# Second self attention: output product from rounded halves, weighted values split by ScalarE and VectorE, one copy of the transposed weights by ScalarE

**Profiler page.** One profiled execution on the slowest core, in us unless ns is written; L12 is line 12 of the kernel. 1 busy time (PEld: TensorE's weight loads), 2 busy tenths in 40 slices (PEclk: granted clock), 3 DMA queues, 4 the chain that ended last, 5 costly groups with the idle time before them and its releaser, 6 DMA issues. The chain is left out here.

```text
span 1659.3 us, 32375 instructions
## 1 busy us (share of the span) xinstructions
PE 1588.3 (96%) x11462; PEld 1318.4 (79%) x11462; DVE 1098.3 (66%) x2530; ACT 789.5 (48%) x2229; POOL 540.4 (33%) x589
## 2 busy tenths in 40 slices
PE   7999899999999999999999998999999899988997
PEld 6877677888888888888888877999988777655775
DVE  5466577666776766777766664455665488847796
ACT  2355345445454454545545441365512577753532
POOL 1022233433433333343343342445350134345100
PEclk9999999999999999999999998999999999998998
DMA  3000120000000000000002002577420000020000
GB/s 106 26 35 1 57 76 12 11 10 10 10 0 10 10 10 10 10 10 0 10 10 68 1 1 90 176 238 233 160 59 22 26 1 1 2 62 1 1 23 23
DMA packets 48807, 67.44 MB, mean 41 GB/s; under 512 B 11826, under 2 KB 42770, under 8 KB 46034
## 3 DMA queue, kind: packets, MB, share of 16 engines
q1 hardware_dynamic: 47186, 62.66, 11.8%
q0 software_dynamic: 1536, 3.67, 0.7%
HBM read 57.02 MB, written 9.31 MB: 40 GB/s over the span
## 5 line engine op out<-in xcount | busy, mean ns | idle before, releaser
L736 POOL TENSOR_TENSOR l0x_p_even<-l0x_p_even,l0x_inv 112x488 f32<-112x488 f32 x128 | 124.2, 1002 | 318.2 <-DVE l0x_inv L848 318.2
L980 ACT ACTIVATE l0x_p_even<-l0x_p_even,l0x_low 112x488 f32<-112x488 f32 x128 | 88.5, 694 | 146.6 <-DVE l0x_low L838 146.6
L825 DVE TENSOR_TENSOR l0x_kT_lo<-l0x_proj_ps,l0x_kT_hi 128x488 fp32r<-128x488 f32 x128 | 83.8, 665 | 73.0 <-ACT l0x_kT_hi L970 73.0
L736 POOL TENSOR_TENSOR l0f_x<-l0f_x,l0x_inv 112x488 f32<-112x488 f32 x90 | 88.3, 1008 | 104.7 <-DVE l0x_inv L848 104.7
L1133 PE MATMUL l0x_oT_ps<-l0x_pT,l0x_v 122*64 122x112 f32 x2048 | 115.3, 267 | 1.3 <-DVE l0x_pT L844 1.3
L1133 PEld LDWEIGHTS l0x_oT_ps<-l0x_pT,l0x_v 122*64 122x64 f32 x2048 | 101.3, 140 | 16.3 <-issue 11.0
L1095 PE MATMUL l0x_proj_ps<-l0x_wkv_hi,l0x_kvT_hi 128*122 128x512 f32 x256 | 105.8, 413 | 1.5 <-DVE l0x_kvT_lo L807 1.4
L980 ACT ACTIVATE l0f_x<-l0f_x,l0x_low 112x488 f32<-112x488 f32 x90 | 62.3, 693 | 92.0 <-DVE l0x_low L838 92.0
L1086 PE MATMUL l0x_proj_ps<-l0x_kvT_hi,l0x_wkv_hi 128*128 128x488 f32 x256 | 104.6, 408 | 0.0
L1097 PE MATMUL l0x_proj_ps<-l0x_wkv_hi,l0x_kvT_lo 128*122 128x512 f32 x256 | 101.1, 395 | 0.0
L1096 PE MATMUL l0x_proj_ps<-l0x_wkv_lo,l0x_kvT_hi 128*122 128x512 f32 x256 | 100.9, 394 | 0.0
(11 more groups left out here) (431 smaller groups left out, 4447.4 us busy)
## 6 DMA issues: line engine op xcount, KB each, us to landing
l0f_w<-in_l0f_w SPq DMA_DIRECT2D x21, 1024.0 KB, 4.7
l0x_c_rows<-in_ctx SPq DMA_DIRECT2D x16, 375.0 KB
l1x_gram_context<-in_ctx SPq DMA_DIRECT2D x10, 375.0 KB
sorted_x<-l0f_x SPq DMA_DIRECT2D x1, 2816.0 KB, 15.2
l0f_xs<-sorted_x SPq DMA_DIRECT2D x21, 128.0 KB, 2.4
sorted_y<-l0f_z SPq DMA_DIRECT2D x21, 128.0 KB, 2.4
l0f_w<-in_ctx SPq DMA_DIRECT2D x6, 375.0 KB
l0x_wkv<-in_l0x_wkv SPq DMA_DIRECT2D x2, 1024.0 KB, 9.3
```

The source lines that it names most:

```text
L736: nc.gpsimd.tensor_tensor(p_of(j, a, last), p_of(j, a, last), inv[:, j % 2, a:a + 1].broadcast_to([S, KEYS]), ALU.mult).then_inc(pn_ready, 1)
L825: nc.vector.tensor_tensor(kT_lo[:, i, :], proj_ps[:, K_BANK[i], 0:KEYS], kT_hi[:, i, :].bitcast(F32), ALU.subtract).then_inc(k_lo_ready, 1)
L980: nc.scalar.activation(p_of(j, a, last), p_of(j, a, last), ACT.Exp, scale=-1.0, bias=low[:, h:h + 1], accum_out=total[:, h:h + 1]).then_in ...
```

**Timings so far.**

- time, median of 3 runs: 1658.57 us (1656.12 to 1659.95)
- profiled execution, its own time: 1661.18 us
- profiled execution, span of the trace: 1659.3 us
- mean granted TensorE clock: 0.985 of full speed
- busy over the span: PE 96%, PEld 79%, DVE 66%, ACT 48%, POOL 33%

**Computes.**

```python
xn = layer_norm(x, gamma)
q = (xn @ Wq).reshape(B, S, HEADS, DIM_HEAD).transpose(0, 2, 1, 3) * SCALE
k, v = jnp.split(x @ Wkv, 2, axis=-1)
sim = jnp.einsum('bhid,bjd->bhij', q, k)
attn = jax.nn.softmax(jnp.where(j_idx > i_idx, neg, sim), axis=-1)
out = jnp.einsum('bhij,bjd->bhid', attn, v)
out = out.transpose(0, 2, 1, 3).reshape(B, S, HEADS * DIM_HEAD)
return out @ Wo          # Wo is 1024 x 256
```

**Modification.**

- The product with `wo` takes three rounded (F32R) products for each chunk of 128 rows, high by high, high by low and low by high, in place of one in full precision.
- ScalarE's copy of the weighted values now writes their rounded half, `oT_hi`; VectorE subtracts it from PSUM to make `oT_lo`, and the product waits for that.
- ScalarE copies the transposed weights of the second half of the heads; VectorE keeps the first.
- `wo` is loaded during the projections, into rows that are free; ScalarE rounds it and GpSimd makes the low half, at the start of the loop.
- The semaphores of the block before are cleared.

```diff
 # vector
+                def split_o(b, k):
+                    dve.wait_ge(o_ready, 2 * b + k + 1)
+                    nc.vector.tensor_tensor(oT_lo[:, 4 * k:4 * k + 4].rearrange("p h s -> p (h s)"), o_ps[:, k, 0:4 * S],
+                                            oT_hi[:, b % 2, 4 * k:4 * k + 4].rearrange("p h s -> p (h s)").bitcast(F32),
+                                            ALU.subtract).then_inc(o_lo_ready, 1)
-                copy_pT(0, 0)
-                copy_pT(0, 1)
+                copy_pT_low(0)
                 invert_sums(dve, 1, 0)
                 for b in range(B):
+                    split_o(b, 0)
                     if b + 2 < B:
                         mask_scores(dve, b + 2, 0, p[b % 2])
                     if b + 1 < B:
                         invert_sums(dve, b + 1, 1)
+                    split_o(b, 1)
                     if b + 2 < B:
                         mask_scores(dve, b + 2, 1, p[b % 2])
                         find_shift(dve, b + 2, 0, p[b % 2])
                     if b + 1 < B:
-                        copy_pT(b + 1, 0)
+                        copy_pT_low(b + 1)
                     if b + 2 < B:
                         find_shift(dve, b + 2, 1, p[b % 2])
-                    if b + 1 < B:
-                        copy_pT(b + 1, 1)
 # scalar
+                def copy_pT_high(b):
+                    act.wait_ge(pT_done, 2 * b + 2)
+                    since(act, o_done, 2 * (b - 1) + 2)
+                    nc.scalar.activation(pT[:, HALF:H, :].rearrange("p (a h) s -> p a (h s)", a=2),
+                                         score_ps[0:S, 2:4, 0:4 * S], ACT.Copy).then_inc(pT_high_ready, 1)
                 for b in range(-1, B - 1):
                     if b + 2 < B:
-                        exp(act, b + 2, range(0, 8), p[b % 2])
+                        exp(act, b + 2, range(0, 4), p[b % 2])
+                    copy_pT_high(b + 1)
+                    if b + 2 < B:
+                        exp(act, b + 2, range(4, 8), p[b % 2])
                         exp(act, b + 2, range(8, 12), p[b % 2])
+                    if b == -1:
+                        for k in range(2):
+                            chunks = slice(4 * k, 4 * k + 4)
+                            nc.scalar.activation(wo_hi[:, chunks], wo_in[:, chunks], ACT.Copy).then_inc(wo_hi_ready, 1)
                     copy_o(b + 1, 0)
                     if b + 2 < B:
                         exp(act, b + 2, range(12, 16), p[b % 2])
 ...
 # gpsimd, ahead of the normalising of sequence 1
+                    if b == 1:
+                        for k in range(2):
+                            chunks = slice(4 * k, 4 * k + 4)
+                            pool.wait_ge(wo_hi_ready, k + 1)
+                            nc.gpsimd.tensor_tensor(wo_lo[:, chunks], wo_in[:, chunks], wo_hi[:, chunks].bitcast(F32),
+                                                    ALU.subtract).then_inc(wo_lo_ready, 1)
 # tensor, project_out
-                    if b == 0 and k == 0:
-                        pe.wait_ge(wo_w, 16)
-                    pe.wait_ge(o_ready, 2 * b + k + 1)
+                    if b == 0:
+                        pe.wait_ge(wo_lo_ready, k + 1)
+                    pe.wait_ge(o_lo_ready, 2 * b + k + 1)
 ...
-                        done = nc.tensor.matmul(y_ps[0:S, b % 2, 0:D], oT[:, b % 2, c, :], wo[:, c, :],
-                                                start=(c == 0), stop=(c == HP - 1))
+                        y = y_ps[0:S, b % 2, 0:D]
+                        nc.tensor.matmul(y, oT_hi[:, b % 2, c, :], wo_hi[:, c, :], start=(c == 0), stop=False)
+                        nc.tensor.matmul(y, oT_hi[:, b % 2, c, :], wo_lo[:, c, :], start=False, stop=False)
+                        done = nc.tensor.matmul(y, oT_lo[:, c, :], wo_hi[:, c, :], start=False, stop=(c == HP - 1))
 # sync, in the block of the projections
+                sp.dma_start(wo_in, A["l1a_wo"].rearrange("(h p) n -> p h n", p=128)).then_inc(wo_w, 16)
+                clear_spent(sp, spent)
 ...
```

More of the change, by code:

```diff
@@ L1915, in loads, with l1_attention @@
                 (self.wv[:], A["l1a_wv"].rearrange("(c p) n -> p c n", p=128)))
-def l1_attention(nc, x, stats, norms, w, projections, next_w, rows_spare, ident, passed, A):
+def l1_attention(nc, x, stats, norms, w, projections, next_w, rows_spare, spare_rows, ident, passed, A, spent):
     H, DH = 16, 64
@@ L1938, in l1_attention @@
         qT, kT, v = ph.sb("qT", [128, HP, B * S]), ph.sb("kT", [128, B * S]), ph.sb("v", [S, B, DH])
-        pT, oT = ph.sb("pT", [S, H, S]), ph.sb("oT", [128, 2, HP, S])
+        pT, oT_hi = ph.sb("pT", [S, H, S]), ph.sb("oT_hi", [128, 2, HP, S], F32R)
+        wo_in = spare_rows[:, 2 * QB:4 * QB]
         p_even = ph.sb("p_even", [S, H, S])
@@ L1951, in l1_attention @@
         top_ready, shift_ready, inv_ready = ph.sem("top_ready"), ph.sem("shift_ready"), ph.sem("inv_ready")
-        pn_ready, pT_done, pT_ready = ph.sem("pn_ready"), ph.sem("pT_done"), ph.sem("pT_ready")
+        pn_ready, pT_done = ph.sem("pn_ready"), ph.sem("pT_done")
+        pT_low_ready, pT_high_ready = ph.sem("pT_low_ready"), ph.sem("pT_high_ready")
         wo_w, offset_ready = ph.sem("wo_w"), ph.sem("offset_ready")
+        wo_hi_ready, wo_lo_ready, o_lo_ready = ph.sem("wo_hi_ready"), ph.sem("wo_lo_ready"), ph.sem("o_lo_ready")
         o_done, o_ready, y_done, x_step = ph.sem("o_done"), ph.sem("o_ready"), ph.sem("y_done"), ph.sem("x_step")
@@ L1977, in score @@
             since(pe, masked_ready, 2 * (b - 1) + k + 1)
-            since(pe, pT_ready, 2 * (b - 2) + k + 1)
+            since(pe, (pT_low_ready, pT_high_ready)[k], b - 1)
             for n in range(4 * k, 4 * k + 4):
@@ L2026, in _ @@
                     sp.dma_start(part, source).then_inc(next_w_w, 16)
+                sp.dma_start(wo_in, A["l1a_wo"].rearrange("(h p) n -> p h n", p=128)).then_inc(wo_w, 16)
+                clear_spent(sp, spent)
                 sp.wait_ge(next_w_w, 64)
+                sp.wait_ge(wo_w, 16)
             @block.vector
@@ L2153, in l1_attention @@
         p = (p_even, p_odd)
-        wo = ph.sb("wo", [128, HP, D])
+        wo_hi, wo_lo = ph.sb("wo_hi", [128, HP, D], F32R), ph.sb("wo_lo", [128, HP, D], F32R)
+        oT_lo = ph.sb("oT_lo", [128, HP, S], F32R)
         with nc.Block() as block:
-            @block.sync
-            def _(sp):
-                sp.dma_start(wo[:], A["l1a_wo"].rearrange("(h p) n -> p h n", p=128)).then_inc(wo_w, 16)
             @block.gpsimd
@@ L2176, in _, with copy_pT_low @@
             def _(dve):
[L2177 to L2181, removed]
+                def copy_pT_low(b):
+                    dve.wait_ge(pT_done, 2 * b + 1)
+                    since(dve, o_done, 2 * (b - 1) + 1)
+                    nc.vector.tensor_copy(pT[:, 0:HALF, :].rearrange("p (a h) s -> p a (h s)", a=2),
+                                          score_ps[0:S, 0:2, 0:4 * S]).then_inc(pT_low_ready, 1)
+                def split_o(b, k):
[3 more added lines that the diff above has]
+                                            ALU.subtract).then_inc(o_lo_ready, 1)
                 def update(b):
@@ L2224, in copy_o @@
                     since(act, y_done, b - 1)
-                    nc.scalar.activation(oT[:, b % 2, 4 * k:4 * k + 4].rearrange("p h s -> p (h s)"), o_ps[:, k, 0:4 * S],
+                    nc.scalar.activation(oT_hi[:, b % 2, 4 * k:4 * k + 4].rearrange("p h s -> p (h s)"), o_ps[:, k, 0:4 * S],
                                          ACT.Copy).then_inc(o_ready, 1)
+                def copy_pT_high(b):
[3 more added lines that the diff above has]
+                                         score_ps[0:S, 2:4, 0:4 * S], ACT.Copy).then_inc(pT_high_ready, 1)
                 for b in range(-1, B - 1):
                     if b + 2 < B:
-                        exp(act, b + 2, range(0, 8), p[b % 2])
+                        exp(act, b + 2, range(0, 4), p[b % 2])
+                    copy_pT_high(b + 1)
+                    if b + 2 < B:
+                        exp(act, b + 2, range(4, 8), p[b % 2])
                         exp(act, b + 2, range(8, 12), p[b % 2])
+                    if b == -1:
+                        for k in range(2):
+                            chunks = slice(4 * k, 4 * k + 4)
+                            nc.scalar.activation(wo_hi[:, chunks], wo_in[:, chunks], ACT.Copy).then_inc(wo_hi_ready, 1)
                     copy_o(b + 1, 0)
@@ L2246, in transpose_p @@
                     else:
-                        pe.wait_ge(pT_ready, 2 * (b - 1) + k + 1)
+                        pe.wait_ge((pT_low_ready, pT_high_ready)[k], b)
                     pe.wait_ge(pn_ready, 2 * b + k + 1)
@@ L2254, in weigh_values @@
                 def weigh_values(b, k):
-                    since(pe, o_ready, 2 * (b - 1) + k + 1)
-                    pe.wait_ge(pT_ready, 2 * b + k + 1)
+                    since(pe, o_lo_ready, 2 * (b - 1) + k + 1)
```

(5 more changed lines are left out.)

**Predicted.** The prediction took a ScalarE-VectorE ring of 8.91 us a sequence to bound the loop. About 24 us over 14 rounds plus 2 to 3 us once made about 26 us, so 1685 us, range 1676 to 1693.

**After the run.** The kernel now needs 1.7% more time.

The changed kernel took 1687.70 us, median of 4 runs (1685.55 to 1690.26), beside 1659.09 us for the kernel before, median of 4 runs (1656.12 to 1659.95): a ratio of 1.0171, 95% interval 1.0158 to 1.0184. That is 28.6 us more. The profiled execution took 1687.06 us, its span is 1685.1 us and its mean granted TensorE clock 0.982 (0.985 before).

A forecast was written before the change was run, and what follows sets the result against it.

The forecast's parts named there:

- a ring of ScalarE and VectorE: In the loop, 6.38 us of ScalarE and 2.53 us of VectorE follow each other, 8.91 us a sequence.
- both pieces: Work added between exponentials and second mask: VectorE's split with its wait, and ScalarE's weights copy; 1.65 to 1.75 us a round.
- a shorter product buys nothing: TensorE's product with `wo` cannot shorten the loop; otherwise, 61.8 to 46 us, time near 1643; chance of faster 0.05.
- the second split and the output copy that it waits for: On VectorE before the second mask: 0.53 us of ScalarE's copy, then about 0.55 of split; 0.83 us more a round.
- the copy of transposed weights on ScalarE: Half the transposed weights, copied between ScalarE's exponentials: 917 ns, about 0.82 us a round after overlap.
- 14 rounds: Passes of the loop that pay the added 1.65 to 1.75 us each: about 24 us.
- The start: One-time cost of ScalarE's rounding of `wo` and GpSimd's subtractions: 2 to 3 us.
- rounding `wo`: Once, on ScalarE: two copies of about 1 us each.
- GpSimd's subtractions: Once, they may hold the second sequence up by up to 1 us.

**Why the prediction was right.**

The main cause of the loss is that the change puts work into a ring of ScalarE and VectorE that already set the round of the loop. With both pieces taken out of it again, and the new product kept, 21.7 of the 28.6 us came back (1665.99 us, from 1687.70; 1659.09 before the change).

- **What bounds the loop.** The prediction said that TensorE looked full, but that ScalarE's exponentials and VectorE's second mask and first maximum follow each other in a closed ring of 8.91 us, so that a shorter product buys nothing. This held in the runs. TensorE's busy time fell from 126.2 of 128 us to 92.9 of 116.6, and the round grew from 8.91 to 10.60 us. A kernel in which the product did not wait for the low halves, and took the high halves in their place, needed 1686.2 us with the same round, 10.60. With both pieces out of the ring and the shorter product kept, the round was 9.21 us, not below 8.91. The Trainium skill, in "Perfetto Trace Analysis", section "Identifying the Most-Contended Engine", sends the reader to the engine with the highest occupancy, and says there that matmul busy time is not a good measure of how close TensorE is to its limit. In this loop the warning is the part that the runs bear out: TensorE's matmuls were busy for 98.6% of the stretch before the change, and shortening them did not shorten the round.
- **What the change adds to the ring.** The prediction gave 0.83 us for the second split and the output copy that it waits for, and 0.82 us for the copy of transposed weights on ScalarE. The trace shows 0.84 and 0.80. Moving VectorE's second split behind the second mask and the first maximum took the round to 9.74 us and the time to 1676.8; giving the copy of transposed weights back to VectorE took it to 9.80 us and 1674.6.
- **How often.** The prediction counted 14 rounds at 1.65 to 1.75 us, about 24 us. The trace has 12 settled rounds and two longer ones, and 14 x 1.69 = 23.7 us.
- **The start: a term that was too small.** The prediction allowed 2 to 3 us for rounding `wo` and for GpSimd's subtractions. The first two rounds hold 3.9 us beyond what recurs. Of these, 1.99 us are the rounding, which was right. For 1.46 us ScalarE's copy waits for transposed weights that GpSimd, busy with the subtractions for 4.76 us, had held up; "up to 1 us" had been allowed for that. Another 0.36 us is a longer wait at the end of the first round. The trace shows this; no run took it away by itself. With the copy of transposed weights back on VectorE, these two rounds were 2.35 us shorter, of which 1.60 is the copy's own time.
- **The end: a term that was left out.** From the last round's first exponential to the last update of `x`, it grew by 1.2 us. In the last sequence but one, TensorE waited 2.99 us for a low half, and the product behind that wait ran at a granted clock of 0.50 and took 2.70 us. In the kernel with the copy back on VectorE the clock stayed at 1.00 there, the same product took 1.50 us, and the end 1.55 us less. So the two traces put the 1.2 us down to the clock; no run changed the clock alone. The two small terms, of the start and the end, are why the sum, 26 us, came out below the measured 28.6.

What stays open is the rest of 7 us with both pieces taken out of the ring. Its settled rounds of 9.21 us account for 12 x 0.30 = 3.6 of it; they are set also by a second chain of VectorE's copy, TensorE's product with the values, the scores and the mask. Its one trace is of an execution of 1670.85 us, 4.9 above the median, with first rounds of 12.05 and 11.72 us: besides 1.99 us of rounding, ScalarE waits 1.62 us in the second for weighted values behind a product that ran at a granted clock of 0.50 and took 2.75 us, where the next one took 1.49. How much of that the median execution has is not shown.

**What to carry to other kernels.**

When an engine looks full, follow one round from an engine's first instruction to the same instruction of the next round: if the pieces close without a gap through other engines, work taken from the full engine need not gain anything, and what an instruction list places between the pieces is paid once a round; here 1.64 us put in made the round 1.69 us longer. An operation that waits for another engine belongs behind the work that the other engine is waiting for: the same split of VectorE's cost 11 us more in front of the mask than behind it. Idle time ahead of an engine does not show what to repair until its wait has been taken away; here TensorE stood idle for 18.6 us ahead of the product with `wo`, and when 7.8 us of that were taken away, the round did not change.

**What the runs showed of the hardware.**

The granted clock of TensorE fell to half in the first rounds of the changed kernel, which it did not do in the same place before. The windows of the changed kernel show it (columns as in the windows above):

```profile
1320.00:1322.00 2.00, 0.00 (x0) 0.00 (x0) 1.96 (x3) 2.00 (x9) 0.00 (x0) 0.81 0.00 0
1322.00:1324.00 2.00, 1.95 (x6) 0.77 (x8) 0.20 (x1) 2.00 (x12) 0.00 (x0) 0.50 0.03 8
```

The clock fell within the first of these stretches, so that 0.81 is a mean of two levels. TensorE stood idle for 2.20 us there, and it did so for the same 2.20 us in the kernel before, where the clock stayed at 1.00: the same gap at the same place may or may not cost the clock. While it was at 0.50, the lower of its two levels (1.2 and 2.4 GHz), the scores of one sequence took 3.15 us where they take 1.83. The Trainium skill, in "TensorE: Matmul & The Clock Gate", section "What's actually happening", describes two such levels, with activity releasing the lower one; the trace agrees, with 0.50 and 1.00 in the stretches that do not mix them. ScalarE worked without a gap from 1319.84 until past 1329 us, so this fall is not shown to have cost time. From 1335 to 1338 us, in the second round, the clock was at 0.50 again. Eight transposes that ScalarE's copy waits for took 1.29 us as it fell, where the eight before them took 0.95, so up to 0.34 of that copy's 1.46 us is the clock's.

At the end the low clock lay in the way of the product, as the timeline of the changed kernel shows:

```profile
1478.57 0.55 PE L2298 MATMUL l1a_y_ps<-l1a_wo_hi,l1a_oT_hi 128*112 128x256 f32 x1 [2.99 <-DVE l1a_oT_lo L2194]
1478.92 0.41 PE L2299 MATMUL l1a_y_ps<-l1a_wo_lo,l1a_oT_hi 128*112 128x256 f32 x1
1479.14 0.42 PE L2300 MATMUL l1a_y_ps<-l1a_wo_hi,l1a_oT_lo 128*112 128x256 f32 x1
```

From 1478.5 to 1481.5 us the granted clock was 0.50. From the second on, the 12 matmuls of this product start 0.21 to 0.22 us apart, and the rounded products of the routed experts, at full clock, 0.12.
